# A cross-attention and feed-forward kernel: order of ScalarE's first context tile, packed bias, moved mark, shorter opening

### What does this kernel compute?

```python
def attn(Q, K, V):                       # weights 256 x 256
    q, k, v = Q @ Wq + bq, K @ Wk + bk, V @ Wv + bv
    s = where(mask == 0, -1e9, einsum('bqd,bkd->bqk', q, k) * 0.25)
    return einsum('bqk,bkd->bqd', softmax(s), v) @ Wo + bo
def ffn(x):                              # ternary(w): w over its mean |w|, rounded, clipped to -1..1
    h = gelu(x @ ternary(W1).T + b1)
    return h @ ternary(W2).T + b2
x = x + tanh(g_xattn) * attn(layernorm(x), ctx, ctx)
x = x + tanh(g_ffn) * ffn(layernorm(x))
```

### What was edited?

Four edits. ScalarE takes Wvo's high part before the first context tile's high part. b1 is no longer a load of its own but comes as eight more columns of the packed biases, and two waits count one load less. The marks of W1's tile a2 move from key tile 1 to key tile 2 of the first batch's second half, behind Q1 and the columns K3. In the prologue Z0 and UB change places on TensorE and VectorE, the warm-up has 9 matmuls in place of 11, and the one filler matmul before Z0 is gone.

```diff
-PRO = ["M", "UB", "Z0", "G0", "Z1", "UC", "G1", "Wvo", "bvo"]
+PRO = ["M", "Z0", "UB", "G0", "Z1", "UC", "G1", "Wvo", "bvo"]
-WARM = 11
+WARM = 9
 FIRST_KEY = [{4: ["S1", "S2"], 6: ["a0"], 7: ["a1"], 10: ["A0"], 11: ["b0"], 12: ["b1"]},
-             {1: ["a2"], 3: ["b2", "A1"], 5: ["O0", "b3"], 6: ["A2"], 7: ["a3"], 9: ["A3"]}]
+             {2: ["a2"], 3: ["b2", "A1"], 5: ["O0", "b3"], 6: ["A2"], 7: ["a3"], 9: ["A3"]}]
-        bias3, _ = region("bias3", [P, 3, DC], F32)
-        bqc, bkc, bvc = (bias3[:, i, :] for i in range(3))
-        b1c, _ = region("b1c", [P, FT], F32)
+        columns, _ = region("columns", [P, 3 * DC + FT], F32)
+        bqc, bkc, bvc = (columns[:, DC * i:DC * (i + 1)] for i in range(3))
+        b1c = columns[:, 3 * DC:]
@@ sync
             for dst, src in ((tb1, bo), (tb2, b2)):
                 sp.dma_start(dst[:], src.partition_broadcast(P)).then_inc(bias_loaded, 16)
-            load_column(sp, b1c, b1, bias_loaded)
             load_mask(2)
@@ tensor, prologue
                 for i, name in enumerate(PRO):
-                    if name == "Z0":
-                        keep_busy(1)
                     exchange(i, name, i % EB, 0)
@@ scalar
-            act.dma_start(bias3[:], biases.rearrange("p (i c) -> p i c", i=3)
-                          ).then_inc(biases_loaded, 16)
+            act.dma_start(columns[:], biases).then_inc(biases_loaded, 16)
...
             exps(0, 0, 1)
+            first("Wvo")
             context_high(0, 0)
-            first("Wvo")
-            act.wait_ge(bias_loaded, 5 * 16)
+            act.wait_ge(bias_loaded, 4 * 16)
             nc.scalar.activation(tg[:], graw[:], ACT.Tanh).then_inc(gate_ready, 1)
             context_high(0, 1)
             context_high(0, 2)
@@ vector
-                    dve.wait_ge(bias_loaded, 5 * 16)
+                    dve.wait_ge(bias_loaded, 4 * 16)
...
             first("M")
-            first("UB")
             apply_tile(2)
             first("Z0")
+            first("UB")
             apply_tile(3)
@@ host
-_PACKED = ['L0_xattn_bq', 'L0_xattn_bk', 'L0_xattn_bv']
+_PACKED = ['L0_xattn_bq', 'L0_xattn_bk', 'L0_xattn_bv', 'L0_ffn_b1']
```

More of the change, by code:

```diff
@@ L184, in pro_hi, with build @@
     return sum(map(by_act, PRO[:PRO.index(name)]))
-def build(nc, x, ctx_in, mask, g_x, g_f, WqT, WkT, WvT, Wo, bo, W1T, b1, W2T, b2, ctxT, biases,
+def build(nc, x, ctx_in, mask, g_x, g_f, WqT, WkT, WvT, Wo, bo, W1T, W2T, b2, ctxT, biases,
           out):
@@ L360, in load_x @@
             queue.dma_start(dst[:], of(xv, b, "b p t d -> (b p) t d")).then_inc(done, 16)
-        def load_column(queue, dst, src, done):
-            queue.dma_start(dst[:], src.rearrange("(c p) -> p c", p=P),
-                            allow_slow_non_contiguous=True).then_inc(done, 16)
         @block.sync
@@ L1422 @@
     laid["biases_packed"] = _np.concatenate(
-        [_np.asarray(inputs[name]).reshape(2, 128).T for name in _PACKED], axis=1)
+        [_np.asarray(inputs[name]).reshape(-1, 128).T for name in _PACKED], axis=1)
     for name in laid:
```

### What does the profiler show before the change?

The page is one execution under the profiler, slowest core; times in us unless marked ns, Lnnn a source line. Parts: engine busy times, 40 slices in busy tenths (PEclk is TensorE's granted clock), DMA queues, the critical chain, the costliest instruction groups (busy, mean ns, idle before and its releaser), DMA issues.

```text
span 284.0 us, 5454 instructions
## 1 busy us (share of the span) xinstructions
PE 275.4 (97%) x2012; PEld 266.5 (94%) x2012; DVE 209.3 (74%) x703; ACT 176.1 (62%) x328; POOL 71.3 (25%) x69
## 2 busy tenths in 40 slices
PE   7899999989999999999999999999999999999995
PEld 7798999989999999999999999999999999999894
DVE  3886999988975599797576499797576586445765
ACT  1777988991675986540494986560294987521751
POOL 1020590297120193000110085000202068002020
PEclk9999999999999999999999999999999999999999
DMA  7899525000600237000420154200240130000011
GB/s 245 286 300 369 199 48 186 2 1 0 226 7 33 69 123 232 3 2 0 151 83 2 44 177 154 79 2 1 69 165 2 37 112 2 0 3 0 0 39 37
DMA packets 22066, 24.81 MB, mean 87 GB/s; under 512 B 3348, under 2 KB 18200, under 8 KB 22040
## 3 DMA queue, kind: packets, MB, share of 16 engines
q1 hardware_dynamic: 21352, 23.94, 25.8%
q10 hardware_dynamic: 688, 0.53, 0.6%
HBM read 22.37 MB, written 2.10 MB: 86 GB/s over the span
## 4 chain that ended last, share of the span: by engine, by line
PE 67%; ACT 10%; DVE 10%; SPq 5%; DMA 4%; issue 3%; DVEq 0%; ACTq 0%
PE s_ps L520 20%; PE acc L711 20%; PE e_ps L520 13%; PE e_ps L515 8%; PE acc L744 6%; DMA c_raw<-in_ctx_dram 4%; ACT e_ps L927 3%; ACT pt_hi L934 2%; SPq L380 2%; DVE pt_lo L1304 2%; DVE pt_lo L1064 1%; ACT under L880 1%; ACT cT_hi L859 1%; SPq L376 1%; ACT below L886 1%
## 5 line engine op out<-in xcount | busy, mean ns | idle before, releaser
L711 PE MATMUL acc<-pt_hi,c_hi 128*128 128x256 f32 (+1 forms) x208 | 61.1, 294 | 0.0
L711 PE MATMUL acc<-pt_hi,c_lo 128*128 128x256 f32 (+1 forms) x208 | 58.8, 283 | 0.0
L711 PE MATMUL acc<-pt_lo,c_hi 128*128 128x256 f32 (+1 forms) x208 | 58.7, 282 | 0.0
L520 PE MATMUL s_ps<-cT_hi,qT_hi 128*128 128x400 f32 (+1 forms) x128 | 47.5, 371 | 1.6 <-DVE qT_lo L1059 0.7
L1064 DVE TENSOR_TENSOR pt_lo<-e_ps,pt_hi 128x512 fp32r<-128x512 f32 (+1 forms) x64 | 36.8, 586 | 13.6 <-ACT pt_hi L830 12.9
L458 POOL TENSOR_TENSOR c_lo<-c_raw,c_hi 128x1024 fp32r<-128x1024 f32 (+1 forms) x16 | 31.3, 1989 | 58.9 <-ACT c_hi L852 43.4
L520 PE MATMUL s_ps<-cT_hi,qT_lo 128*128 128x400 f32 (+1 forms) x128 | 44.2, 345 | 0.0
L520 PE MATMUL s_ps<-cT_lo,qT_hi 128*128 128x400 f32 (+1 forms) x128 | 44.2, 345 | 0.0
L830 ACT ACTIVATE pt_hi<-e_ps 128x512 fp32r<-128x512 f32 (+1 forms) x64 | 31.3, 508 | 19.9 <-PE e_ps L515 19.9
L497 POOL TENSOR_TENSOR xr<-xr,tb 128x256 f32<-128x256 f32 x16 | 11.9, 765 | 115.4 <-DVE xn L1186 115.4
L1129 DVE CUSTOM_DVE_ANT_0 probs<-s_ps,mbias 128x402 f32<-128x402 f32 (+1 forms) x64 | 36.5, 570 | 5.8 <-issue 5.8
(11 more groups left out here) (143 smaller groups left out, 587.6 us busy)
## 6 DMA issues: line engine op xcount, KB each, us to landing
cT_raw<-in_ctx_turned_dram SPq DMA_DIRECT2D x12, 512.0 KB, 5.2
c_raw<-in_ctx_dram SPq DMA_DIRECT2D x4, 1536.0 KB
xr<-in_x_dram SPq DMA_DIRECT2D x4, 512.0 KB, 4.4
out_dram<-xr SPq DMA_DIRECT2D x7, 256.0 KB, 2.1
mask_i<-in_mask_SxS_ik_dram SPq DMA_DIRECT2D x4, 400.2 KB, 7.9
xl<-in_x_dram SPq DMA_DIRECT2D x3, 512.0 KB, 4.1
w1raw<-in_L_ffn_W_dram SPq DMA_DIRECT2D x1, 1024.0 KB, 9.4
w2raw<-in_L_ffn_W_dram SPq DMA_DIRECT2D x1, 1024.0 KB, 9.6
```

Source lines behind the costliest of these rows:

```text
L520: ins = nc.tensor.matmul(ps, l, r, start=start and i == 0, stop=stop and i == len(parts) - 1)
L711: ins = nc.tensor.matmul(acc[h][:, d * D:(d + 1) * D], l, r, start=k == 0 and d == 0 and i == 0, stop=k == KT - 1 and d == DC - 1 and i == ...
```

### How long did it take before?

| | |
|---|---|
| time, median of 3 runs | 285.16 us (284.78 to 286.25) |
| the profiled execution: its time / its span | 285.76 us / 284.0 us |
| TensorE matmul busy | 275.4 us, 97% |
| VectorE, ScalarE, GpSimd busy | 209.3, 176.1, 71.3 us |
| mean DMA rate, HBM read / written | 87 GB/s, 22.37 / 2.10 MB |
| chain that ended last | PE 67%, ACT 10%, DVE 10%, SP's queue 5%, DMA 4% |

### Faster or slower?

Run time went down by 0.58%.

In the first comparison the changed kernel took 283.80 us (median of 8, 283.52 to 284.02) against 285.71 us of the kernel before: ratio 0.9942, 95% interval 0.9925 to 0.9959. In a second one, beside two of the experiments, it took 283.84 us (median of 12, 283.58 to 285.85) against 285.32 us: ratio 0.9965, 0.9948 to 0.9982. It is faster by 1.5 to 1.9 us at the median, and the forecast of 283.6 us, range 282.6 to 285.0, held it.

What follows compares the result with a forecast made beforehand. TensorE was taken to carry the kernel, busy 275.4 of the 284.0 us span, so only its waits count. 285.16 - 0.7 - 0.2 - 0.6 = 283.66, written as 283.6 us; range 282.6 to 285.0.

Steps and rivals of the forecast that it cites:

- The stop behind c_raw: First context tile: vo_hi ahead of ScalarE's wait for c_raw spares TensorE its stop at the next score, 0.7 us.
- The opening: Opening before G0: gives nothing; UB's weight loads now stand between Z0 and G0, shorter warm-up ends in a weight wait.
- The sum: Whole kernel: gains of 0.7, 0.2 and 0.6 us taken off 285.16, giving 283.66, so 283.6 us.
- ScalarE's context tiles: Context tiles on ScalarE: start no later, as c_raw gets on its way earlier without b1's own load; 0.2 us allowed.
- The mark: First batch's second half: a2 behind qT_hi removes VectorE's 0.63 us idle for qT_hi; gain 0.6 us.
- The way to slower: Around G0 and first scores: clock falls to half, adding some 2 us, 286 us; slower given 0.08.

### Why was the prediction right in its sum and wrong in two steps?

The main cause of the outcome is the new order at the context tile and the new opening together. With either one put back alone the kernel took 284.75 and 284.54 us, with both put back 284.70, and with both in place 283.84: 0.7 to 0.9 us hang on having both. The moved mark keeps another 0.4 us (284.28 us without it). What is left of the 1.48 us, some 0.2 by subtraction (285.32 - 284.70 - 0.44), falls to the packed bias or to noise; the packed bias was not run alone. The forecast's own sum gives 283.66 us, which it wrote as 283.6.

**The stop behind c_raw: right in mechanism, by itself worth nothing that could be measured.** The prediction said that VectorE's vo_lo, stuck behind ScalarE's wait for the context, stopped TensorE at the next score, and that the new order takes the whole stop, 0.7 us. In the trace the stop went: the score after T0, the ninth of the first batch, started 1.29 us after T0 before and 0.36 us after it now, so 0.93 us. But with this edit alone in the kernel before, the time moved by 0.16 us, inside the noise (ratio 0.9994, 0.9978 to 1.0011).

**The opening: wrong.** The prediction gave it nothing, since UB, a bias product, only moved from one wait to another and the shorter warm-up ends in a wait for Wk. The failed step is "the opening gives nothing": putting it back cost 0.7 us at the median. It was read from one execution, in which M, the product that waits for Wk, started at 5.75 us and had ended before xl was ready, so that UB cost next to nothing ahead of Z0, which turns xl. In other executions M ran later. With the old opening, M at 6.43 and 7.03 us gave G0, the first product of x with M, at 11.08 and 11.26, with UB and the filler, 1.1 us, standing between M's end and Z0 while xl was ready. With the new opening, M at 6.33 gave G0 at 10.04. The longer warm-up also held M itself: in two traces with the old opening Wk landed near 5.75 us (issued at 1.25, 4.5 us on its way), but M started at 6.43 and 6.03, behind the warm-up. The shorter one did end in a wait for Wk, of 0.39 to 0.61 us, in all four traces that have it. How the 0.7 us divide between the order and the warm-up was not run.

**The sum: terms that do not add.** The prediction added the gains as if they stood one behind the other. Two things hold TensorE at the first batch's ninth score, its own way through the opening and the landing of c_raw, and the later one counts. The trace of the kernel before shows the second (opening early, G0 at 10.27, TensorE idle 0.69 us for the masking, the score at 28.09); the trace with the new order alone shows the first (G0 at 11.08, no stop, the score at 27.97). Taking away one leaves the other. That the sum came out near (1.5 forecast, 1.5 to 1.9 measured) is luck: the opening's unforeseen share made up for what the new order does not give alone. One point stays open. In neither trace with the packed bias and the old order at the context tile did TensorE stop: with that order alone put back M took 3.78 us and TensorE was late, with the opening put back too c_raw landed early, at 24.10. So the stop behind the slower medians of these two kernels is inferred from the times and not seen in a trace.

**ScalarE's context tiles: not shown.** 0.2 us were allowed for an earlier c_raw. The main context load went out at 9.91 us in place of 14.47, yet ScalarE, waiting for it both times, got it only 0.75 us earlier, with the DMA engines' mean busy share at 1.01 and 1.09 from 16 to 24 us. TensorE did gain another 0.35 us between the ninth score and the first context matmul (11.40 us in place of 11.75), but that is the new order's too: with the new order alone in the kernel before, b1's load still in the queue, the same stretch took 11.39 us. In that execution of the kernel before the stop was thus worth 1.28 us in all. For the earlier c_raw there is only what the subtraction above leaves.

**The mark: right, and partly given back.** 0.6 us were forecast. The second batch's first score gained 0.71 us in the trace, and the product O1 gave 0.29 of them back, since VectorE's chain through the second norm, not TensorE, now sets O1's start. With the mark alone put back the score started at 60.30 us and O1 at 71.93, in place of 59.67 and 71.59. One operation of that norm, on 128x4 elements, took 0.51 us where it had taken 0.22. That goes with the mark: 0.51 or 0.52 us in all five traces with the moved mark, 0.22 to 0.24 in the three with the old place. In all eight it ended 0.70 to 0.72 us after GpSimd's operation on w2raw had begun, so that it looks held behind that operation; no run tested this.

**The way to slower: seen in one execution, not at the median.** A fall of the clock after a shorter warm-up was priced at 2 us. In the trace with the new opening and the old order at the context tile M ran at about half pace, 3.78 us for 1.99, after 0.58 us of idle, and G0 came at 11.71. In a trace of the changed kernel, after 0.61 us of idle, M took 1.99 and G0 came at 10.04. So it is not the gap alone. Nor is it what sets the kernels apart: with only the mark put back, the same opening on the same chip as that kernel, 11 of 12 executions lie between 284.07 and 284.48 us. Whether the changed kernel's two executions at 285.41 and 285.85 us were of that kind was not traced.

### What carries over to other kernels?

Where two chains meet at one instruction, the gain of each is the distance to the other, so run the two edits together before either is written off. One trace shows one execution: compare its time with the list of all times, and ask how an opening that hangs on loads looks when they land a microsecond later. In such an opening put the work whose inputs are sure to be there, or which the critical chain waits for, right behind the late load, leave the side products for the wait that follows, and look whether the warm-up ends before the load lands: here the longer one held up the load's first user by some 0.3 and 0.7 us in two traces.

### What did the runs show of the hardware?

The pace of TensorE's opening differs between executions of one kernel: the 9 warm-up matmuls, 18 in the trace, took 3.81, 3.86, 4.14 and 4.21 us, the 11, 22 in the trace, 4.21, 4.61 and twice 5.06, and the product M took 1.99 us as a rule, 1.89 in one trace, 2.41 in one and 3.78 in one, about half the pace: one of its matmuls lasted 0.63 us there and 0.38 at the faster pace. The granted clock in the rows is 1.00, the higher level of 2.4 GHz, in all of these stretches. The Trainium skill's page "TensorE: Matmul & The Clock Gate", Part 1, warns that on trn2 the recorded clock events have been seen to be unreliable; these traces fit that, as one and the same row of 1.00 stands over both paces, so that the matmuls' own durations have to be read beside it.

A VectorE operation on 128x4 elements with two inputs took 1.02 us (0.16 elsewhere in the same chain) and ended at 67.14 us, when GpSimd's w2T, begun 0.15 us before it, ended at 67.13; in the kernel before, the same operation took 1.02 us and ended at 69.03, GpSimd's at 69.01. The Trainium skill's page "SBUF — State Buffer", section "Who interferes with whom", says that a VectorE instruction with two SBUF inputs contends with a GpSimd instruction that reads SBUF, and that the shared ports are an exclusive lock; these traces agree.

SyncE's issue of a load can itself take 5 us. Without b1's load the long issue did not vanish but moved to a later load: 4.98 us at mask 2 before, 5.28 us at the context's last rows after. In all eight traces one such issue lasts 4.1 to 6.1 us, at mask 2 where b1 has its own load and at the context's last rows where it has not.
